# A fused decoder layer on eight cores: who loads the broadcast B and C rows, where the step sizes are written, and in which order groups of tiles are prepared

**Trace summary.** One profiled execution on the slowest core, in us unless ns is written; L12 is line 12 of the kernel. 1 busy time (PEld: TensorE's weight loads), 2 busy tenths in 40 slices (PEclk: granted clock), 3 DMA queues, 4 the chain that ended last, 5 costly groups with the idle time before them and its releaser, 6 DMA issues. The chain is left out here.

```text
span 207.4 us, 3049 instructions; the slowest of 8 cores (205.3 to 207.4 us)
## 1 busy us (share of the span) xinstructions
PE 165.5 (80%) x1081; PEld 135.1 (65%) x1081; DVE 138.9 (67%) x189; ACT 117.0 (56%) x365; POOL 76.2 (37%) x51
## 2 busy tenths in 40 slices
PE   6899896999622039975999963999989939999983
PEld 6699896999511049964989962565555427647672
DVE  2455343444030599699859999999999999051664
ACT  2453222346291067797688989878868888122131
POOL 1001010110030056456434765766756865670000
PEclk9999999999955556999699996699999997999997
DMA  6999999999967202398996882065300000000002
GB/s 158 283 306 320 344 249 353 311 348 319 334 161 228 87 0 101 79 264 186 226 222 197 275 268 107 0 202 186 121 0 3 0 0 0 2 3 0 0 0 89
DMA packets 9800, 32.82 MB, mean 158 GB/s; under 512 B 1298, under 2 KB 2418, under 8 KB 9593
## 3 DMA queue, kind: packets, MB, share of 16 engines
q1 hardware_dynamic: 8410, 30.69, 49.9%
q10 hardware_dynamic: 1376, 1.95, 3.5%
HBM read 32.17 MB, written 0.47 MB: 157 GB/s over the span
## 5 line engine op out<-in xcount | busy, mean ns | idle before, releaser
L378 ACT ACTIVATE decay<-dt,a_neg 128x111 f32<-128x111 f32 x256 | 74.3, 340 | 27.2 <-DVE h L789 22.4
L275 POOL TENSOR_TENSOR h<-h,bc_all 128x896 f32<-128x896 f32 x31 | 64.8, 2089 | 64.5 <-DVE h L789 64.5
L789 DVE TENSOR_TENSOR_SCAN h<-decay,drv 128x896 f32<-128x896 f32 x32 | 64.3, 2011 | 7.8 <-ACT decay L378 7.8
L473 PE MATMUL shared<-xnT,wr 128*128 128x112 f32 x256 | 34.7, 293 | 12.6 <-issue 12.3
L456 PE MATMUL y<-ident,h 128*112 128x128 f32 x256 | 37.2, 299 | 9.0 <-POOL h L275 8.8
L456 PEld LDWEIGHTS y<-ident,h 128*112 128x112 f32 x256 | 32.3, 147 | 15.1 <-POOL h L275 14.0
L473 PEld LDWEIGHTS shared<-xnT,wr 128*128 128x128 f32 x256 | 33.1, 209 | 13.4 <-issue 12.7
L779 DVE TENSOR_TENSOR drv<-u,bc_all 128x896 f32<-128x896 f32 x32 | 34.2, 1068 | 10.2 <-DMA bc_all<-bc_rows 10.0
L473 PE MATMUL decay<-xnT,wr 128*128 128x112 f32 x256 | 30.6, 276 | 2.8 <-DMA wr<-w_in 2.0
L473 PEld LDWEIGHTS decay<-xnT,wr 128*128 128x128 f32 x256 | 29.4, 192 | 3.3 <-DVE xs L715 2.9
L554 PE MATMUL shared<-wr,v 128*112 128x512 f32 x64 | 31.2, 612 | 0.0
(11 more groups left out here) (123 smaller groups left out, 131.1 us busy)
## 6 DMA issues: line engine op xcount, KB each, us to landing
wr<-w_in SPq DMA_DIRECT2D x32, 512.0 KB, 15.7
wr<-w_out SPq DMA_DIRECT2D x16, 512.0 KB, 10.8
kv<-ctx SPq DMA_DIRECT2D x1, 1500.0 KB
kT<-ctx_t SPq DMA_DIRECT2D x1, 1500.0 KB, 30.6
bc_all<-bc_rows ACTq DMA_DIRECT2D x3, 448.0 KB, 15.7
wx<-w_x SPq DMA_DIRECT2D x1, 768.0 KB, 15.4
wdt<-w_dt SPq DMA_DIRECT2D x1, 520.0 KB
rw<-w_router SPq DMA_DIRECT2D x1, 256.0 KB, 12.8
```

The lines of the kernel that those rows point to most:

```text
L275: pool.tensor_tensor(hc, hc, c_n, ALU.mult).then_inc(hc_done, 1)
L378: ins = act.activation(decay[q % DECAYS][:, n, i, 1:L], dt[:, tile, 1:L], ACT.Exp, scale=a_neg[:, tile, n0 + n:n0 + n + 1])
L473: last = pe.matmul(o, lhsT=w[:, k * P:(k + 1) * P], rhs=xnT[:, k, :], start=(k == 0), stop=(k == NK - 1))
L789: dve.tensor_tensor_scan(h[:, q % STATES, :, :, :].rearrange("p n i t -> p (n i t)"), D[q % DECAYS][:, 0:NU * ST * L], drv[:, q % DRIVES, ...
```

**Timings so far.**

| | before |
|---|---|
| device time, median of 2 | 209.35 us (208.87 to 209.84) |
| the profiled execution: its time, its span | 209.17 us, 207.4 us |
| TensorE busy | 165.5 us (80%) |
| VectorE busy | 138.9 us (67%) |
| ScalarE busy | 117.0 us (56%) |
| GpSimd busy | 76.2 us (37%) |
| weight tile (512 KB), issue to landing, median | 15.7 us (W_in), 10.8 us (W_out) |
| half of x (224 KB), at the start, issue to landing | 3.4 us |
| a store of the output (112 KB) at the end | 2.3 us |
| the store of B and C (14 KB), issue to landing | 6.2 us |

**Reference program.**

```python
proj = hidden_states @ W_in.T                      # 112 x 4096
x, gate = (proj[..., :D_IN], proj[..., D_IN:])
...
x = jax.nn.silu(xc)                                # causal convolution of 4 taps, then silu
ssm = x @ W_x.T
ts, Bm, Cm = (ssm[..., :R], ssm[..., R:R + N], ssm[..., R + N:])
...
dt = jax.nn.softplus(ts @ W_dt.T + b_dt)
A = -jnp.exp(A_log.astype(jnp.float32))
def step(state, inp):
    dt_t, B_t, C_t, u_t = inp
    dA = jnp.exp(dt_t[..., None] * A)
    state = state * dA + (dt_t * u_t)[..., None] * B_t[:, None, :]
    y = jnp.einsum('bdn,bn->bd', state, C_t)
    return (state, y)
...
y = ys.transpose(1, 0, 2) + x * D
y = y * jax.nn.silu(gate)
return y @ W_out.T
```

**Patch.** SyncE instead of ScalarE stores B and C to DRAM and issues the three broadcast loads. It does so in its own order of work, after the load of tile 20 (gate tile 4), and it waits there for B and C and for the store; the loads of tile 21 and later come behind the broadcasts. The DRAM copy holds B and C of one state side by side, so that each broadcast reads one run of 3584 bytes instead of two of 1792; rows of W_x and the matrix of the means are reordered on the host to fit. VectorE writes the step sizes straight to SBUF, ScalarE's copies of them are gone, and the product dt * x takes both its operands from SBUF. The parts of the step sizes come in their natural order, without a part made early, kept in a buffer of its own (`u_last`) and copied later. Gate tiles are one per unit up to unit 15 with none in units 6 and 11, output tiles start in unit 18 instead of 17. ScalarE makes its 8 decays of a unit in one run.

```diff
@@ -58,20 +58,21 @@
-DT_PARTS = [(0, 2), (2, 4), (4, 8), (12, 16), (8, 12)]
-EARLY = 3
-GATE_TILES = {2: [4], 3: [5], 4: [6], 5: [7], 7: [8], 8: [9], 9: [10, 11], 11: [12], 12: [13], 13: [14], 14: [15]}
-DT_PE = {0: 1, 4: 2, 8: 3, 12: 4}
-OUT_TILES = {**{17 + t: t for t in range(NI - 4)}, 31: NI - 4}
-SOFT_ACT = {0: 1, 4: 2, 8: 3, 12: 4}
+DT_PARTS = [(0, 2), (2, 4), (4, 8), (8, 12), (12, 16)]
+BC_AT = 20
+GATE_TILES = {2: [4], 3: [5], 4: [6], 5: [7], 7: [8], 8: [9], 9: [10], 10: [11], 12: [12], 13: [13], 14: [14], 15: [15]}
+DT_PE = {0: 1, 4: 2, 9: 3, 13: 4}
+OUT_TILES = {**{18 + t: t for t in range(NI - 4)}, 31: NI - 4}
+SOFT_ACT = {0: 1, 4: 2, 9: 3, 13: 4}
 LOG_ACT = {0: 1, 5: 2, 9: 3, 13: 4}
-COPY_ACT = {2: 1, 6: 2, 10: 3, 14: 4}
-STEP_DVE = {1: 1, 6: 2, 10: 3, 14: 4}
-DRIVE_DVE = {1: 1, 7: 2, 10: 3, 15: 4}
-GATE_ACT = {2: 0, 6: 1, 10: 2, 15: 3}
-GATE_DVE = {3: 0, 8: 1, 11: 2, 16: 3}
+STEP_DVE = {1: 1, 6: 2, 11: 3, 14: 4}
+DRIVE_DVE = {1: 1, 7: 2, 15: 3, 23: 4}
+GATE_ACT = {1: 0, 7: 1, 11: 2, 16: 3}
+GATE_DVE = {3: 0, 8: 1, 12: 2, 17: 3}
...
@@ -79,7 +80,7 @@
 def decoder_layer(nc, x, ctx, ctx_t, w_in, w_out, w_x, w_dt, consts, means, w_router, b_router, e_bias, out):
-    bc_rows = nc.dram_tensor("bc_rows", (2, NS * L), F32, kind="Internal").ap()
+    bc_rows = nc.dram_tensor("bc_rows", (NS, 2 * L), F32, kind="Internal").ap()
     with ExitStack() as stack:
...
@@ -108,12 +109,11 @@
         bc = sb("bc", [SSM, L])
-        bc_all = sb("bc_all", [P, 2, NS, L])
+        bc_all = sb("bc_all", [P, NS, 2, L])
         soft = sb("soft", [P, 3, W])
...
         dt = sb("dt", [P, NI, L])
-        u_last = sb("u_last", [P, W])
         drv = sb("drv", [P, DRIVES, NU, ST, L])
...
@@ -232,6 +232,14 @@
                     sp.dma_start(wdt[:, :], w_dt).then_inc(wdt_in, 16)
+                if n == BC_AT:
+                    sp.wait_ge(bc_ready, 1)
+                    sp.dma_start(bc_rows.rearrange("n (s t) -> (n s) t", s=2), bc[R:SSM, :]).then_inc(bc_stored, 16)
+                    sp.wait_ge(bc_stored, 16)
+                    for c in range(1, UPS):
+                        part = bc_rows[c * NU:(c + 1) * NU, :].rearrange("n f -> (n f)")
+                        sp.dma_start(bc_all[:, c * NU:(c + 1) * NU, :, :].rearrange("p n s t -> p (n s t)"),
+                                     part.partition_broadcast(P)).then_inc(bc_in[c - 1], 16)
                 if n == CONTEXT_AT:
...
@@ -322,10 +330,6 @@
-            act.wait_ge(bc_ready, 1)
-            act.dma_start(bc_rows.rearrange("s (n t) -> (s n) t", n=NS), bc[R:SSM, :]).then_inc(bc_stored, 16)
...
@@ -340,12 +344,6 @@
-            def dt_copy(p):
-                act.wait_ge(*((u_ready, p + 1) if p in (1, EARLY) else (dt_ready, p + 1)))
-                act.copy(dt[:, part_tiles(p), :].rearrange("p i t -> p (i t)"),
-                         DT_BANK[p][:, 0:dt_columns(p)]).then_inc(dt_copied, 1)
...
@@ -362,7 +360,7 @@
                 act.wait_ge(bc_full, s + 1)
-                act.copy(bc_all[:, s, 0:NU, :].rearrange("p n t -> p (n t)"), YB[:, 0:NU * L]).then_inc(bc_copied, 1)
+                act.copy(bc_all[:, 0:NU, s, :], YB[:, 0:NU * L].rearrange("p (n t) -> p n t", n=NU)).then_inc(bc_copied, 1)
...
@@ -372,7 +370,7 @@
                         p = dt_part(tile)
-                        act.wait_ge(*((dt_copied, p) if p else (dt_ready, 1)))
+                        act.wait_ge(dt_ready, p + 1)
                         if q >= DECAYS:
...
@@ -392,26 +390,16 @@
             act.wait_ge(a_ready, 1)
-            decays(0, range(NU * ST // 2))
-            act.wait_ge(bc_stored, 16)
-            for c in range(1, UPS):
-                part = bc_rows[:, c * NU * L:(c + 1) * NU * L]
-                act.dma_start(bc_all[:, :, c * NU:(c + 1) * NU, :].rearrange("p s n t -> p s (n t)"),
-                              part.partition_broadcast(P)).then_inc(bc_in[c - 1], 16)
-            decays(0, range(NU * ST // 2, NU * ST))
+            decays(0, range(NU * ST))
             bc_copy(1)
...
                 if q < UNITS - 1:
-                    decays(q + 1, range(NU * ST // 2))
-                if q in COPY_ACT:
-                    dt_copy(COPY_ACT[q])
+                    decays(q + 1, range(NU * ST))
                 if q % UPS == 1 and q >= UPS:
...
                     soft_exp(SOFT_ACT[q])
-                if q < UNITS - 1:
-                    decays(q + 1, range(NU * ST // 2, NU * ST))
                 if q in LOG_ACT:
...
@@ -488,15 +476,8 @@
                 if j == 0 and ks[0] == 0:
-                    if g == 1:
-                        pe.wait_ge(u_ready, 2)
-                        pe.wait_ge(dt_copied, 1)
-                    if g == 2:
-                        pe.wait_ge(u_ready, 3)
-                        pe.wait_ge(dt_copied, 2)
-                    if g == 3:
-                        pe.wait_ge(u_ready, EARLY + 1)
-                        pe.wait_ge(dt_copied, EARLY)
+                    if g:
+                        pe.wait_ge(dt_ready, g + 1)
                 project(("gate", t), GATE_BANK[g][:, j * L:(j + 1) * L], ks)
...
@@ -514,7 +495,7 @@
                 for n in range(NU):
-                    pick = ident[R:SSM, R + s * NS + n:R + s * NS + n + 1].to_broadcast([2 * NS, P])
+                    pick = ident[R:SSM, R + 2 * n + s:R + 2 * n + s + 1].to_broadcast([2 * NS, P])
                     last = pe.matmul(YB[:, n * L:(n + 1) * L], lhsT=pick, rhs=bc[R:SSM, :],
...
@@ -546,8 +527,7 @@
                     pe.wait_ge(sg_ready, NG)
-                    pe.wait_ge(u_ready, len(DT_PARTS))
-                    pe.wait_ge(dt_copied, len(DT_PARTS) - 1)
+                    pe.wait_ge(dt_ready, len(DT_PARTS))
                 w = weights(("out", t))
...
@@ -730,27 +710,20 @@
-                z = DT_BANK[p][:, 0:dt_columns(p)]
-                o = z if p else dt[:, part_tiles(p), :].rearrange("p i t -> p (i t)")
+                o = dt[:, part_tiles(p), :].rearrange("p i t -> p (i t)")
                 dve.wait_ge(z_log, p + 1)
-                dve.scalar_tensor_tensor(o, z, 0.0, soft[:, 2, 0:dt_columns(p)], ALU.max, ALU.add).then_inc(dt_ready, 1)
+                dve.scalar_tensor_tensor(o, DT_BANK[p][:, 0:dt_columns(p)], 0.0, soft[:, 2, 0:dt_columns(p)],
+                                         ALU.max, ALU.add).then_inc(dt_ready, 1)
...
                 j = first % GT
-                z = DT_BANK[p][:, 0:dt_columns(p)] if p else dt[:, part_tiles(p), :].rearrange("p i t -> p (i t)")
-                o = u_last[:, :] if p == EARLY else U[:, j * L:(j + end - first) * L]
-                dve.wait_ge(*((dt_ready, p + 1) if p in (0, 1, EARLY) else (dt_copied, p)))
-                if p != EARLY and first // GT:
+                dve.wait_ge(dt_ready, p + 1)
+                if first // GT:
                     dve.wait_ge(drive_done, UPG * (first // GT))
-                dve.tensor_tensor(o, z, xs[:, first:end, :].rearrange("p i t -> p (i t)"), ALU.mult).then_inc(u_ready, 1)
-            def move_early():
-                dve.wait_ge(u_ready, EARLY + 1)
-                dve.wait_ge(drive_done, UPG * (NG - 1))
-                dve.tensor_copy(U[:, 0:W], u_last[:, :]).then_inc(u_moved, 1)
+                dve.tensor_tensor(u[:, j:j + end - first, :], dt[:, part_tiles(p), :], xs[:, part_tiles(p), :],
+                                  ALU.mult).then_inc(u_ready, 1)
...
@@ -768,7 +741,7 @@
                 p = dt_part(ST * sub)
-                dve.wait_ge(*((u_moved, 1) if p == EARLY else (u_ready, p + 1)))
+                dve.wait_ge(u_ready, p + 1)
                 if q == 0:
...
@@ -778,7 +751,7 @@
                                   u[:, i0:i0 + ST, :].unsqueeze(1).to_broadcast([P, NU, ST, L]),
-                                  bc_all[:, 0, n0:n0 + NU, :].unsqueeze(2).to_broadcast([P, NU, ST, L]),
+                                  bc_all[:, n0:n0 + NU, 0, :].unsqueeze(2).to_broadcast([P, NU, ST, L]),
                                   ALU.mult).then_inc(drive_done, 1)
...
@@ -795,15 +768,13 @@
             for q in range(UNITS):
-                if q in DRIVE_DVE and DRIVE_DVE[q] not in (1, EARLY):
+                if q in DRIVE_DVE and DRIVE_DVE[q] != 1:
                     drive_inputs(DRIVE_DVE[q])
-                if q == UPG * (NG - 1) - 1:
-                    move_early()
                 if 0 < q < UNITS - 1:
...
                     step_sizes(STEP_DVE[q])
-                if q in DRIVE_DVE and DRIVE_DVE[q] in (1, EARLY):
+                if q in DRIVE_DVE and DRIVE_DVE[q] == 1:
                     drive_inputs(DRIVE_DVE[q])
...
@@ -897,18 +868,21 @@
+    rows = np.concatenate([np.arange(R), R + np.arange(2 * NS).reshape(2, NS).T.reshape(-1)])
     shared = {
...
         "w_out": a["L0_attn_W_out"].T.reshape(NI, P, H),
-        "w_x": a["L0_attn_W_x"].reshape(SSM, NI, P).transpose(2, 1, 0),
+        "w_x": a["L0_attn_W_x"][rows].reshape(SSM, NI, P).transpose(2, 1, 0),
```

(9 more changed lines are left out.)

**Effect.**

| | before | after |
|---|---|---|
| device time, median | 209.57 us (208.48 to 211.17, 10 runs) | 192.94 us (192.32 to 194.92, 11 runs) |
| the profiled execution: its time, its span | 209.17 us, 207.4 us | 193.12 us, 191.3 us |
| VectorE busy | 138.9 us (67%) | 138.2 us (72%) |
| ScalarE busy | 117.0 us (56%) | 115.7 us (60%) |
| TensorE busy | 165.5 us (80%) | 165.4 us (86%) |

The account below looks back on a forecast made before the run. The prediction took VectorE to set the pace from first scan to last, with a hole ahead of that. 209.35 - 12.5 (hole) - 0.6 (copy) + 1.0 (given back) = 197.2, then 196.5 us for TensorE's clock; range 193 to 202.

Parts of the forecast that it names:

- The hole in front of the units: Between the first and second scan on VectorE: the second scan starts near 59.5 instead of 72.04, 12.5 us less.
- the empty queues: DMA engines before the broadcasts: with weight tiles 21 and later out of the way, broadcasts at 50.5, landings near 55.5, 58, 60.5.
- the estimate of the landing time: Broadcasts of B and C: 4 to 6 us for the first 448 KB, 2 to 3 us for each further one.
- The early decays: ScalarE before the first scan: decays of unit 0 run in one piece, so the scan starts near 53, not 57.15.
- Given back: I allow 1 us: Units after the hole: held-back weights land from about 62, TensorE has less slack for the same work; 1 us added.
- a copy: In the units: the copy of 0.60 us goes.
- The clock: TensorE in the early units: it idles less at half clock, taking the forecast from 197.2 to 196.5 us.
- The danger named: Gate and output tiles: twelve held-back weight tiles starve them, TensorE falls over 12 us behind, about 211 us; slower 0.03.

**Why the prediction was nearly right on the hole and wrong on the sum.**

The predicted time was 196.5 us with a range from 193 to 202; 192.94 us were measured, just under it. The kernels with one thing put back ran on other chips, where the kernel before took 211.47 or 210.92 us; what they lose is the difference of the ratios to it, times 210 us, with about 1 us of uncertainty either way.

**The hole in front of the units: right in size.** The prediction had the second scan near 59.5 instead of 72.0; in the trace it starts at 59.57. The main cause of the outcome is this hole: 12.5 of the 16.6 us, because VectorE, which needs the broadcast copies of B and C for its second and third product, gets the first of them 5.9 us after its issue at 50.8 instead of 12.9 us after one at 54.1.

**Its reason: half right, and the size in part luck.** The prediction gave the whole of it to the empty queues and estimated 4 to 6 us for the first 448 KB; the order of B and C in memory had no term. Two undoings share it. With only the old order back (two runs of 1792 bytes per partition instead of one of 3584) the changed kernel took 199.34 us (ratio 0.9488 against 0.9196), a loss of 6.1 us. With only six more weight tiles ahead of B and C it took 200.00 us (0.9450), a loss of 5.3 us: the store of 14 KB landed after 9.5 us instead of 3.2. With SyncE's store and broadcasts and empty queues put into the kernel before, in the old order, that took 204.14 us instead of 211.47, 7.0 us less by the ratio, and the second scan started at 65.9, not 59.5. So the estimate of the landing time came out right by luck, for a transfer whose layout had not been looked at; for the old layout, with queues as empty, it was 9.1 to 9.6 us.

**The early decays: right.** The first scan was expected near 53 and came at 52.1 instead of 57.2. But that is not what is paid for: with ScalarE as issuer, stopping half-way through its first decays, and the queues empty the first scan came 2.2 us later (53.6 against 51.4 us, medians of the cores) and the kernel was as fast as the changed one (193.76 us, ratio 0.9152 against 0.9196), as VectorE waits for the broadcasts next.

**"Given back: I allow 1 us" is the step that failed.** The stretch from the second scan on was taken as bound by VectorE, with 0.6 us for a copy as the only gain and 1 us of new waits, so 0.4 us longer in all. It got shorter: 98.7 to 95.0 us on the cores of the two profiles, 99.0 to 93.7 us as medians of the cores. The miss of 3.6 us is this one: 4.2 us in this stretch, less 0.7 us that the prediction had taken for the clock. VectorE's window of 10.00 us busy in 10 was from 150 to 160 us; between 80 and 110 us VectorE waited for decays (1.62 and 0.59 us) and for step sizes (1.88 us), in rows that the prediction left out. With the old places of the gate tiles and step sizes put back, the kernel took 197.29 us (ratio 0.9325, a loss of 2.7 us) and the stretch was 96.6 us: placement is 3 us of its 5.3. The remaining 2.4 us lie in the decays made in one run, the copies that are gone and the order of the parts, which no run separated; in the kernel with the old places no core waited for decays between 72 and 150 us, where before each lost 1.8 to 2.4 us, so those waits do not hang on the places.

**The clock.** The prediction took 0.7 us for less idling of TensorE at half clock. TensorE can be granted two levels, 1.2 and 2.4 GHz, shown as 0.50 and 1.00. Before:

```profile
54.00:58.00 4.00, 1.42 (x12) 1.06 (x10) 0.85 (x1) 2.07 (x7) 0.00 (x0) 0.99 0.98 316
58.00:62.00 4.00, 0.62 (x4) 0.54 (x4) 1.17 (x1) 3.97 (x15) 2.07 (x1) 0.50 0.64 126
...
74.00:80.00 6.00, 4.30 (x20) 4.33 (x21) 5.54 (x6) 5.79 (x19) 4.17 (x2) 0.50 0.00 0
```

TensorE was busy for 1.42 of the 4 us before the clock fell at 58 us, and it stayed at 0.50 until 80 us. After, it was busy for 2.06 of the 4 us from 54 to 58 us; the clock is 0.72 at 58 to 62 us, 0.50 at 62 to 70 us, where TensorE worked 4.00 of the last 4 us, and 1.00 from 70 to 110 us. It is low again later (0.55 at 110 to 120 us, where it was 1.00 before). That the clock itself gave time was not isolated.

**The danger named** was that the weight tiles held back would starve TensorE. No wait of TensorE for a weight tile appears between 54 and 70 us, where its waits are for GpSimd (1.47 and 1.23 us) and for VectorE's step sizes (1.76 us); the DMA engines moved 324 and 351 GB/s from 62 to 66 and from 66 to 70 us.

**What to carry to other kernels.**

When a small transfer sits on the critical path, look at what is queued ahead of it and at the run length per partition of its layout as two separate costs; here each cost 5 to 6 us of 210. An engine that is full in one window of a stage need not be in the next: read its waits over the whole stage before calling the stage bound by it. A wait in the middle of a group of work that another engine needs can pass on: ScalarE's 1.98 us between two halves of its decays became 1.62 us of VectorE. It costs nothing where that engine has to wait for something later anyway, as in the first 8 decays.

**What the hardware showed that was not expected.**

A broadcast load from DRAM, in which all 128 partitions read the same bytes, starts slowly in both layouts. With runs of 1792 bytes it moved at 47 GB/s for 4 us (DMA engines 47% busy, 0.29 us per packet), then at 86 GB/s for 4 us (84% busy, 0.27 us), and only then at 256 GB/s (85% busy, 0.09 us per packet; measured in the kernel before, with SyncE's store and broadcasts put into it, at 52 to 56, 56 to 60 and 60 to 62 us). In the changed kernel, with runs of 3584 bytes, the first packets took 0.29 us each too (at 52 to 54 us), but in the next 4 us the engines moved 282 GB/s with 0.19 us per packet, the first weight tiles behind the broadcasts included. So neither the time of a packet nor that of a byte was fixed. The Trainium skill, "DMA: Bandwidth & Descriptors", section "Why small descriptors are slow (HBM only)", names a fixed overhead of about 3 cycles per packet beside one cycle per 32 bytes. From that figure an estimate is 59 cycles for 56 useful ones against 115 for 112, a difference of 3% per byte. The first landing came 9.1 to 9.6 us after its issue against 5.9, so here the measurement decides, and something else is at work. What it is was not shown. The order changes the source address of each run as well as its length, and on the eight cores the gap between the first two scans then varied from 7.6 to 13.0 us, with the new order from 4.6 to 8.2 us.

A store of only 14 KB took 1.4 to 3.3 us on the eight cores with empty queues and 6.0 to 7.2 us behind weight tiles (9.5 us with six more tiles in its own queue, on the core of the profile), and what depends on it can't be issued sooner: at this size the wait is made of other transfers.
